# Own-half attention units first, and six value tiles ahead in the second expert layer

## What was changed

The attention's units are reordered so that all four own-half units come first, and each unit loads its own keys (8 loads instead of 7). Stacks of group 1 use the banks of group 0. The own half's residual, norm and gates come correspondingly earlier. Values of three heads' own tiles come first in the second layer; four half tiles are made within the last attention steps, six tiles altogether before the slots, and the slots run five tiles ahead instead of three. The sync queue's loop of weight loads is unchanged.

```diff
 V_AHEAD, O_BEHIND, O_BEHIND_2 = 3, 8, 6
+V_AHEAD_2 = 5
-BEFORE_NORM, BEFORE_STACK, BEFORE_ATTENTION, BEFORE_GATES, BEFORE_TURNS = (19, 4), 3, 7, 8, 2
+BEFORE_NORM, BEFORE_STACK, BEFORE_ATTENTION, BEFORE_GATES, BEFORE_TURNS = (19, 4), 3, 7, 3, 2
-FIRST_TILES = ((0, 0), (0, 1), (1, 0), (1, 1), (0, 2), (0, 3), (1, 2), (1, 3))
-PRELUDE_TILES = 4
+FIRST_HEADS = 3
+FIRST_TILES = tuple((h, k) for tiles in (range(OT), range(OT, QT)) for h in range(FIRST_HEADS) for k in tiles)
+PRELUDE_TILES = FIRST_HEADS * OT
-UNITS = ((0, 0), (0, 1), (1, 0), (2, 0), (3, 0), (1, 1), (2, 1), (3, 1))
-KEY_LOADS = (0, 1, 2, 3, 1, 2, 3)
+UNITS = ((0, 0), (1, 0), (2, 0), (3, 0), (0, 1), (1, 1), (2, 1), (3, 1))
-FIRST_HALF = 4
+FIRST_HALF = 3
-BACK_STEP, ..., LOGITS_STEP = (FIRST_SUMS + i for i in (2, 3, 4, 7, 9, 11))
-EARLY_PICKS = 6
+BACK_STEP, ..., LOGITS_STEP = (FIRST_SUMS + i for i in (2, 4, 5, 8, 10, 12))
+EARLY_PICKS, PICKS_STEP, WEIGHTS_STEP = 6, 69, 72
+FIRST_VALUES = {71: (0, 0), 74: (0, 1), 77: (1, 0), 84: (1, 1)}
+EVICT_STEP = 81
...
@@ sync: attention loads
-            set_queries(0)
-            set_queries(1)
-            set_keys(0)
-            set_queries(2)
-            set_keys(1)
-            for n in range(3, 7):
+            for n in range(2):
+                set_queries(n)
+                set_keys(n)
+            for n in range(2, 6):
                 set_queries(n)
             set_keys(2)
+            set_queries(6)
+            set_keys(3)
             set_queries(7)
-            for m in range(3, len(KEY_LOADS)):
+            for m in range(4, len(UNITS)):
                 set_keys(m)
@@ tensor
-                o, left_by = take("stack", i, (5 + c,) if g == 0 else EXPONENTS)
+                o, left_by = take("stack", i, (5 + c,) if g <= 1 else EXPONENTS)
...
+                if s in FIRST_VALUES:
+                    w, half = FIRST_VALUES[s]
+                    values(FULL + w, half)
-            values(FULL, 0)
+            for half in range(2):
+                values(FULL + 2, half)
             turn_back(1, (7,))
-            values(FULL, 1)
+            values(FULL + 3, 0)
             project(1, (6,))
+            values(FULL + 3, 1)
             for half in range(2):
-                values(FULL + 1, half)
+                values(FULL + 4, half)
...
             score(FULL)
-            for w in range(2, PRELUDE_TILES):
-                for half in range(2):
-                    values(FULL + w, half)
-                if w == 2:
-                    query(H + 1)
+            query(H + 1)
+            for half in range(2):
+                values(FULL + 5, half)
...
             for s in SECOND_SLOTS:
-                if s + V_AHEAD < FULL:
-                    values(FULL + s + V_AHEAD, 0)
-                    values(FULL + s + V_AHEAD, 1)
+                if s + V_AHEAD_2 < FULL:
+                    values(FULL + s + V_AHEAD_2, 0)
+                    values(FULL + s + V_AHEAD_2, 1)
@@ vector
-                if s == LOGITS_STEP + 1:
+                if s == PICKS_STEP:
                     plus_one(2)
                     for i in range(EARLY_PICKS):
                         pick(2, i)
+                if s == WEIGHTS_STEP:
+                    for i in range(EARLY_PICKS, PICKS):
+                        pick(2, i)
+                        for j in TOTALS_AT.get(i, ()):
+                            total(2, j)
+                    for i in range(WEIGHTS):
+                        weight(2, i)
+                if s == EVICT_STEP:
+                    values(FULL)
...
-                if s < 4:
-                    values(FULL + 1, (s, s + 1))
-                if s == 4:
+                if s == 0:
                     row_max(FULL)
-                if 5 <= s < 9:
-                    values(FULL + 2, (s - 5, s - 4))
-                if s == 9:
+                if 1 <= s < 5:
+                    values(FULL + 3, (s - 1, s))
+                if s == 5:
                     query(H + 1)
+                if 6 <= s < 10:
+                    values(FULL + 4, (s - 6, s - 5))
```

More of the change, by code:

```diff
@@ L83 @@
 HEADS_STEP = 14
-FIRST_HALF = 4
+FIRST_HALF = 3
 FIRST_SUMS = UN * FIRST_HALF + SUMS_STEP
-BACK_STEP, PROJECT_STEP, RESIDUAL_STEP, XN_STEP, XT_STEP, LOGITS_STEP = (FIRST_SUMS + i for i in (2, 3, 4, 7, 9, 11))
-EARLY_PICKS = 6
+BACK_STEP, PROJECT_STEP, RESIDUAL_STEP, XN_STEP, XT_STEP, LOGITS_STEP = (FIRST_SUMS + i for i in (2, 4, 5, 8, 10, 12))
+EARLY_PICKS, PICKS_STEP, WEIGHTS_STEP = 6, 69, 72
+FIRST_VALUES = {71: (0, 0), 74: (0, 1), 77: (1, 0), 84: (1, 1)}
+EVICT_STEP = 81
 QUERY_STEP = UN * (len(UNITS) - 1) + COPY_STEP
@@ L108, in values_until @@
 def values_until(j, k):
-    if H <= j < H + 2:
+    if H <= j < H + FIRST_HEADS:
         return FULL + FIRST_TILES.index((j - H, k)) + 1
@@ L160, in unit_at @@
     return n if rest == 0 and 0 <= n < len(UNITS) else None
-def load_of(n):
-    return max(0, n - 1)
 def second_tile(s):
@@ L455, in set_keys @@
             def set_keys(m):
-                g = KEY_LOADS[m]
+                g = UNITS[m][0]
                 sp.wait_ge(qk_split, stacked(g, 1) + 1)
@@ L461, in set_keys @@
                 else:
-                    sp.wait_ge(mb_mm, UN * m)
+                    sp.wait_ge(mb_mm, UN * (m - 1))
                 for j in range(GH):
@@ L833, in turned @@
                 g, half = UNITS[n]
-                m = load_of(n)
+                m = n
                 o, left_by = take("turned", i, EXPONENTS)
@@ L904, in _ @@
                     for c in keys if unit_at(s, step) is not None else ():
-                        if s == LOGITS_STEP and c == keys[1]:
-                            prep_logits(1, (0,), TILES_RANGE[0])
                         gathered(unit_at(s, step), c)
@@ L912, in _ @@
                 if s == BACK_STEP:
-                    turn_back(0, (0,))
+                    turn_back(0, EXPONENTS)
                 if s == PROJECT_STEP:
-                    project(0, (1,))
+                    project(0, EXPONENTS)
                 if s == XT_STEP:
                     transpose_part(2, 0, (2,))
-            values(FULL, 0)
+                if s == LOGITS_STEP:
+                    prep_logits(1, (0,), TILES_RANGE[0])
+                if s in FIRST_VALUES:
[3 more added lines that the diff above has]
+                values(FULL + 2, half)
             turn_back(1, (7,))
-            values(FULL, 1)
+            values(FULL + 3, 0)
             project(1, (6,))
+            values(FULL + 3, 1)
             for half in range(2):
-                values(FULL + 1, half)
+                values(FULL + 4, half)
             spin("spin", 6, (7,), BEFORE_NORM[1])
@@ L1202, in _ @@
             first_queries()
-            copy_transposes()
             for s in range(END):
@@ L1206, in _ @@
                     stack(*STACK_AT[s - 1])
+                if s == 5:
+                    copy_transposes()
                 if s == HEADS_STEP + 1:
                     head_values()
+                if s == BACK_STEP + 1:
+                    copy_back(0)
                 if s == LOGITS_STEP + 1:
@@ L1216, in _ @@
                     query(H)
+                if s == EVICT_STEP:
+                    values(FULL)
+            values(FULL + 1)
+            copy_back(1)
             tables_for(ACT.Sqrt)
-            copy_back(1)
+            values(FULL + 2)
+            values_hi(FULL)
             deviations(2)
@@ L1224, in _ @@
             prep_exp(2, TILES_RANGE[1])
[L1225 to L1228, removed]
+            values(FULL + 3)
+            values_hi(FULL + 1)
             query(H + 1)
             softmax(FULL)
-            values(FULL + 3)
-            values_hi(FULL + 1)
+            values(FULL + 4)
+            values_hi(FULL + 2)
             copy_pt(FULL)
+            values(FULL + 5)
+            values_hi(FULL + 3)
             for s in SECOND_SLOTS:
@@ L1239, in _ @@
                     context(H + context_slot(s, 1))
[L1240 to L1244, removed]
+                if s == FULL - V_AHEAD_2:
+                    values_hi(FULL + s + V_AHEAD_2 - 2)
+                    values_hi(FULL + s + V_AHEAD_2 - 1)
+                if s + V_AHEAD_2 < FULL:
+                    values(FULL + s + V_AHEAD_2)
                 u = output_tile(s - O_BEHIND_2)
@@ L1249, in _ @@
                     copy_pt(second_tile(s - 1 + SCORES_AHEAD))
-                if 0 <= s + V_AHEAD - 2 < FULL - 2:
-                    values_hi(FULL + s + V_AHEAD - 2)
+                if 0 <= s + V_AHEAD_2 - 2 < FULL - 2:
+                    values_hi(FULL + s + V_AHEAD_2 - 2)
                 if u is not None and s % 2 == 0:
@@ L1616, in over_sums @@
                                          mrd[:].unsqueeze(3).to_broadcast([P, UT, GH, DH]), ALU.mult)).then_inc(on_ready, 1)
-            def copy_back(i):
-                c = slice(*(P * t for t in TILES_RANGE[i]))
-                v.tensor_copy(oO[:, c], place("back", i)[:, c])._wait_ge(ont_mm, i + 1).then_inc(oo_ready, 1)
```

(38 more changed lines are left out.)

## The computation

```python
x = x + 0.5 * ffn(layernorm(x))      # 8 heads, 8 experts each, top 2 of 8 gates
x = x + mha(layernorm(x))            # 16 heads of 8 columns
x = x + 0.5 * ffn(layernorm(x))
# ffn, per head h:
xv  = einsum('bsd,hedp->bshep', x, v_w)          # values of all 8 experts
v   = einsum('bshep,bshe->bhsp', xv, gate_v)     # gated sum over experts
att = softmax(einsum('bhqp,bhkp->bhqk', q, k) / sqrt(128))
ctx = einsum('bhqk,bhkp->bqhp', att, v)
out = einsum('bshep,hepd->bsd', ctx * gate_o, o_w)
```

## The kernel as it stood

| what | value |
|---|---|
| median of 3 runs | 376.43 us (375.01 to 376.73) |
| the profiled execution's own time | 376.41 us |
| its span on the slowest core | 374.9 us |
| PE busy (matmul) | 354.5 us, 95% |
| DVE, ACT, POOL busy | 294.1, 291.1, 235.8 us |
| chain that ended last, share of PE | 70% |
| attention, steps | about 192 to 255 us |
| second layer, slots | 276 us to the end |
| granted TensorE clock of the core shown | 1.000 |

### Profiler output for the unedited kernel

How to read it: one execution, slowest core, us unless ns; L and a number is a source line. 1 busy time by engine, 2 the same in 40 slices (tenths; PEclk the granted TensorE clock), 3 DMA queues, 4 the chain that set the end, 5 groups by cost and what they waited for, 6 DMA issues and landing times.

```text
span 374.9 us, 6978 instructions; the slowest of 8 cores (372.5 to 374.9 us)
## 1 busy us (share of the span) xinstructions
PE 354.5 (95%) x1933; PEld 276.6 (74%) x1933; DVE 294.1 (78%) x855; ACT 291.1 (78%) x855; POOL 235.8 (63%) x421
## 2 busy tenths in 40 slices
PE   6989899999999999999998999999899988999997
PEld 5856678878888888776666777665577877888886
DVE  3799968787888786869968888758887677787775
ACT  3568898989999998976588766676768787798874
POOL 1066589999999999975748010100356667887784
DMA  5937326564655348653503221230011064436330
GB/s 146 255 113 225 100 70 188 150 212 126 190 150 171 111 146 237 179 227 129 205 17 79 50 68 40 55 116 0 4 52 59 2 225 144 168 138 227 113 115 14
DMA packets 27961, 46.99 MB, mean 125 GB/s; under 512 B 2065, under 2 KB 22930, under 8 KB 23826
## 3 DMA queue, kind: packets, MB, share of 16 engines
q1 hardware_dynamic: 27778, 46.54, 39.8%
q10 hardware_dynamic: 144, 0.00, 0.0%
HBM read 26.81 MB, written 16.91 MB: 117 GB/s over the span
## 4 chain that ended last, share of the span: by engine, by line
PE 70%; DVE 16%; ACT 5%; issue 3%; DMA 2%; SPq 1%; POOL 1%; ACTq 0%; DVEq 0%; POOLq 0%
PE bank L574 14%; PE bank L576 13%; PE bank L575 13%; PE bank L651 5%; PE bank L855 4%; PE bank L841 4%; PE bank L820 4%; DVE vt L1506 3%; PE bank L666 3%; PE bank L665 3%; PE bank L664 3%; DVE ot L1522 2%; DMA selraw<-in_L_ffn_sel_o_w 1%; ACT vt L1076 1%; SPq L452 1%
## 5 line engine op out<-in xcount | busy, mean ns | idle before, releaser
L1506 DVE SCALAR_TENSOR_TENSOR vt<-bank,gate,vt 128x128 f32<-128x128 f32 x256 | 72.2, 343 | 28.3 <-ACT vt L1076 28.2
L1076 ACT ACTIVATE vt<-bank,gate 128x128 f32<-128x128 f32 x256 | 73.3, 383 | 7.5 <-PE bank L576 3.4
L1764 POOL TENSOR_TENSOR vt<-vt 128x256 f32<-128x256 f32 x64 | 47.9, 748 | 42.4 <-DVE vt L1506 42.4
L1109 ACT ACTIVATE ot<-bank,gn 128x128 f32<-128x128 f32 x192 | 55.2, 381 | 10.2 <-PE bank L576 8.5
L1522 DVE SCALAR_TENSOR_TENSOR ot<-bank,gn,ot 128x128 f32<-128x128 f32 x184 | 51.4, 342 | 4.8 <-ACT ot L1109 4.6
L1554 DVE TENSOR_TENSOR pt<-bank,pt 128x512 fp32r<-128x512 f32 x48 | 33.0, 687 | 19.6 <-ACT pt L1097 19.4
L574 PE MATMUL bank<-wv,xhl 128*128 128x512 f32 x108 | 44.1, 409 | 2.4 <-DVE ot L1522 1.0
L1594 DVE TENSOR_REDUCE mmax<-bank 128x1 f32<-128x512 f32 x64 | 41.0, 684 | 6.2 <-PE bank L820 6.1
L1184 ACT ACTIVATE pm<-bank 128x512 f32<-128x512 f32 x64 | 34.1, 608 | 14.1 <-PE bank L841 14.1
L576 PE MATMUL bank<-wv,xhl 128*128 128x512 f32 x108 | 42.5, 394 | 0.0
L575 PE MATMUL bank<-wv,xhl 128*128 128x512 f32 x108 | 42.4, 393 | 0.0
(11 more groups left out here) (209 smaller groups left out, 862.6 us busy)
## 6 DMA issues: line engine op xcount, KB each, us to landing
wv_split<-wv SPq DMA_DIRECT2D x8, 1024.0 KB, 5.1
wo_split<-wo SPq DMA_DIRECT2D x8, 1024.0 KB, 8.3
wo<-wo_split SPq DMA_DIRECT2D x8, 1024.0 KB, 6.4
wv<-wv_split SPq DMA_DIRECT2D x6, 1024.0 KB, 9.4
rawv<-in_L_ffn_v_w SPq DMA_DIRECT2D x8, 512.0 KB, 6.8
rawo<-in_L_ffn_o_w SPq DMA_DIRECT2D x8, 512.0 KB, 9.2
wv_third<-wv_split SPq DMA_DIRECT2D x2, 1024.0 KB, 7.0
alone_k<-qk SPq DMA_DIRECT2D x28, 64.0 KB, 2.0
```

The source lines that it names most:

```text
L1076: last = activation(vt[:, w % 2, e * P:(e + 1) * P], o[:, e * P:(e + 1) * P], ACT.Copy, scale=gate[:, f, k, h * E + e:h * E + e + 1])
L1109: last = activation(ot[:, u % 3, e * D:(e + 1) * D], o[:, e * D:(e + 1) * D], ACT.Copy, scale=gn[:, j % 2, k, e:e + 1])
L1506: last = v.scalar_tensor_tensor(o, p[:, e * P:(e + 1) * P], gate[:, f, k, h * E + G + e:h * E + G + e + 1], o, ALU.mult, ALU.add)
L1764: own.then(g_.tensor_tensor(a[:, 0:2 * P], a[:, 0:2 * P], a[:, 2 * P:4 * P], ALU.add)._wait_ge(v_dve, w + 1))
```

## Timing with the edit

Run time went up by 6.6%.

| | us | against the kernel before |
|---|---|---|
| kernel before, median of the four runs of this comparison | 375.75 (375.01 to 376.73) | |
| changed kernel, median of four runs | 400.13 (399.54 to 401.92) | ratio 1.0659, 95% interval 1.0638 to 1.0680 |

The profiled execution of the changed kernel took 401.92 us; its slowest core, core 0, has a span of 400.4 us. The other cores end between 392.0 and 398.9 us. The predicted range ended at 394.

A forecast was written before the change was run, and what follows sets the result against it. TensorE was taken to bound the second layer's loop, with the value weights' arrival deciding: 376.4 + 17.1 - 2.8 - 2.1 - 1 + 1.5 = 389.1 us, lowered to 388 for stalls partly given back; range 380 to 394.

The forecast's parts named there:

- waits for value weights: Second layer's loop: loads of the fifth to eighth head come late, stalling TensorE 7.4, 4.7, 2.5 and 2.5 us, 17.1 together.
- clock behind those waits: Second layer's loop, after each stall: no slowdown was foreseen; a little of the stalls was probably given back, 388 for 389.1.
- two value tiles leave the loop, a wait for an eviction vanishes: Second layer's loop: two value tiles fewer save 2.8 us; eviction waits of about 1 us vanish in a stall.
- gates and tiles ahead of slot 2: Before the second layer's loop: earlier own-half gates, and other-half picks not waiting for the first value tile's eviction, save 2.1 us.
- start of the attention: Attention: unit 1's queries queue behind unit 0's four key copies and come 2.5 us later, of which 1 us counts.
- value products in the attention's end: Attention's end, where TensorE is nearly full: the value products put there cost 0.5 us more.

## Afterwards

### Why the prediction had the cause and was too small

The prediction was 388 us (380 to 394); the time is 400.1. Its terms against the traces of the slowest cores (the clock's row and the third go by the sums given under them below):

| step of the prediction | foreseen, us | measured, us |
|---|---|---|
| waits for value weights | +17.1 | +14.4 |
| clock behind those waits | no term | about +7 |
| two value tiles leave the loop, a wait for an eviction vanishes | -3.8 | -2.4 |
| gates and tiles ahead of slot 2 | -2.1 | +1.3 |
| start of the attention | +1 | +4.4 |
| value products in the attention's end | +0.5 | +2.1 |

The terms foreseen add up to 12.7 us, the measured ones to 26.8; the changed kernel's attention began 1.2 us sooner, and its span is 25.5 us longer. The step that failed is what follows a stall: the prediction gave the lower clock behind it no term.

The main cause of the slowdown is that the value weights of the fifth to eighth head come too late. The change uses each head's value weights two slots sooner, but the sync queue, in order, asks for them behind the output weights of an earlier head, and those wait for output tiles that did not move. With value weights asked for first and nothing else altered, the changed kernel took 382.9 us instead of 400.1: 17.3 of the 24.4 us. The other way round, the kernel before with its loads held one output tile longer took 392.1 us (one execution) instead of 375.8. Value weights asked for first in the kernel before gave 375.5, so there the loads were hidden.

**The stalls (right; the first two well sized, the last two too long).** The prediction took the issue time, the landing of 9.2 us and the place of the first product, and gave stalls of 7.4, 4.7, 2.5 and 2.5 us. The trace shows 7.0, 4.9, 2.0 and 0.6. The last two came out short because those loads landed 8.2 and 6.8 us behind their issue, not 9.2. A second error went the other way: it reckoned 6.7 us from issue to need for these two, where its own trace has 6.1 and 5.8 (329.74 - 323.64 and 342.13 - 336.37) and the changed kernel's 6.2. Without it the two terms would have been 3.1 and 3.4 us, further off, so that part is luck.

**The clock behind a stall (the step that failed by omission).** The prediction let a stall cost only its own length and even gave a little of it back, saying 388 where its sum was 389.1. In the changed kernel TensorE stood for 7.0 us and then ran 6.5 us at a granted clock of 0.53, 17 products where 31 ran with the clock full, which is 6.5 x 0.47 = 3.1 us; the two later stretches, at 0.76 for 7.5 us and 0.72 for 6 us, give an estimated 1.8 and 1.7. That is 6.6 in all, and the loop's own sum leaves as much: 19.0 us longer, less 14.4 of waits, plus the 1.4 and 1.0 that left it by the next paragraph, is 7.0. With idle products keeping TensorE busy in the first two stalls the clock stayed at 1.00: the loop became 4.9 us shorter in the profiled execution and the kernel took 397.6 us, 2.5 less. So the cause of the low clock is shown; its full size is an estimate. The Trainium skill, in "TensorE: Matmul & The Clock Gate", section "Part 1: The HAM clock gate", gives an idle state of the engine's clock at 1.2 GHz and a busy one at 2.4 GHz. By that rule 0.53 is a stretch spent almost wholly at the lower level, and the trace agrees: products there start 0.43 us apart instead of 0.23.

**Two tiles out of the loop (half as much), an eviction wait gone (right).** The prediction took 2.8 us off for twelve products that leave the loop and 1 us for a wait of VectorE's evictions that a stall swallows. Without the weight stalls the loop took 97.2 us against 98.6 before, 1.4 less; two waits of 0.5 us for ScalarE's exponentials were in it that the kernel before did not have, and where the rest of the 2.8 us stays was not isolated. Of the two eviction waits of the kernel before,

```profile
PE bank L574 <- DVE ot L1522: 1.9, 2, 1.0
```

both are still there without the stalls, and one is left in the changed kernel (0.9 us): the other, 0.97 us, fell into the first stall, as foreseen.

**The stretch from the second layer's first query to slot 2 of its loop (wrong sign).** The prediction counted 2.1 us gained because the other half's gates need not wait for the first tile's eviction. What it passed over is that the change fills the wait for the norm with more value tiles than there are banks: four banks, and the last filling product waits for one that VectorE empties only after the normalised tokens. The transposes of those tokens stand behind it in TensorE's program and came 3 us late. With value weights first and the fifth tile moved behind the transposes the kernel took 379.7 us instead of 382.9 with value weights first alone. The stretch then took 20.0 us against 20.9 in the kernel before, so 0.9 of the 2.1 us gained is there once the tile is out of the way.

**The start of the attention (mis-sized).** The prediction said that the second unit's queries come 2.5 us later, and let 1 us count. All of it counted: the product that needs them started 8.1 us behind the attention's first score product instead of 5.6 (TensorE waited 2.53 us for them, before 0.71), and 1.9 us more went by at a lowered clock, 0.58 and then 0.56. With ten idle products in that wait, in the kernel with the two repairs above, the time was 378.2 us instead of 379.7. The reason given, key copies ahead in the queue, is half of it: the copies of the queries began at 196.00 us, right behind the keys' (end 195.86), but GpSimd completed the second group's query stack, which they read, only at about 195.8 (the first of these two instructions), and the old order, with both units of the first group ahead, did not need it yet:

```profile
194.53 2.53 POOL L1892 TENSOR_TENSOR qk<-sh,sf 128x512 fp32r<-128x512 f32 x2 [4.58 <-ACT sf L1165]
```

So without the key copies ahead the queries could hardly have come sooner. That reading was not tried by a run.

**The attention's end (mis-sized).** Three half tiles at 0.7 us went where TensorE is full, and the stage that ends behind them grew by 2.1 us, not 0.5. No run took them out by themselves.

What stays open: with all three repairs (weights first, the tile later, idle products) the kernel still took 378.2 us, 2.4 more than the kernel before. Its trace puts 2.5 us at the start of the attention and 2.0 in the stage of the added value products, against 0.3 us less ahead of slot 2 and 1.5 less from there on. Neither the late queries nor the added products were taken away by themselves.

### What to carry to other kernels

When work is moved ahead, move the loads that feed it: read what each load waits for in its own queue, and ask first for the data that is needed first. In-order engines make a filling product dangerous just ahead of the critical one; fill only as many tiles as there are free banks. Expect a stall of TensorE to cost more than its length, as the products behind it may run at the low clock: here 7.0 us of standing cost an estimated 3.1 us more.

### What the runs showed that was not expected

The clock does not answer to the same wait alike on all cores. Behind the wait of 2.5 us for the second unit's queries, core 0 of the changed kernel ran at 0.56 from 203 to 206 us; core 5, in the same execution and with the same wait of 2.5 us, kept 1.00 all the way from 198 to 206 us:

```profile
198.00:206.00 8.00, 6.45 (x36) 5.32 (x37) 6.11 (x11) 4.51 (x9) 4.55 (x7) 1.00 0.26 64
```

The eight cores do not get their weights equally fast. In the changed kernel's profiled execution core 0 (400.4 us) and core 5 (392.0 us) ask for the same two loads; the fifth head's value weights landed after 8.9 us on the one and after 7.0 us on the other:

```profile
wo<-wo_split SPq DMA_DIRECT2D x1, 1024.0 KB, 4.8
wv<-wv_split SPq DMA_DIRECT2D x1, 1024.0 KB, 7.0
```

Core 5's first two stalls were 5.0 and 2.8 us, against 7.0 and 4.9 on core 0. All stalls for value weights together were 14.4 us on core 0, and between 9.3 and 13.5 on the other cores. In the kernel before, where the loads are hidden, the cores lie within 2.4 us of each other (372.5 to 374.9); here within 8.4. Of two loads issued 0.4 us apart the second landed 2.9 us behind the first on core 0 and 2.6 on core 5. The Trainium skill, in "DMA: Bandwidth & Descriptors", section "Queues, rings and completion order", says that each DMA engine consumes the descriptors of a queue in ring order. The trace agrees as far as it goes: the output weights, issued first, landed first. In the kernel with value weights first, two loads of value weights with no output weights ahead of them landed in 5.8 us each; issued second in a pair, the four loads of the changed kernel's core 0 took 6.8 to 9.5.
